# Cross-attention and expert layer on one core: the second batch's rows prepared inside the loop, and another order of TensorE's work in a slot

**Profile.** How to read it: one execution, slowest core, us unless ns; L and a number is a source line. 1 busy time by engine, 2 the same in 40 slices (tenths; PEclk the granted TensorE clock), 3 DMA queues, 4 the chain that set the end, 5 groups by cost and what they waited for, 6 DMA issues and landing times.

```text
span 498.6 us, 7077 instructions
## 1 busy us (share of the span) xinstructions
PE 461.5 (93%) x2540; PEld 287.5 (58%) x2540; DVE 413.4 (83%) x678; ACT 234.1 (47%) x320; POOL 151.8 (30%) x174
## 2 busy tenths in 40 slices
PE   0267879999999999999999999999999999999997
PEld 0256545555555655455555656455555556988875
DVE  5999988878898897988898798979897765678876
ACT  1555726456454745555564646456454441612000
POOL 4658940506233232505142232406132200000000
PEclk9999789999999999999999999999999999999999
DMA  8904023314331332334134224214132900000011
GB/s 191 259 26 43 1 28 79 33 33 44 95 47 26 55 79 42 33 95 44 27 40 107 42 23 104 31 35 45 30 42 37 274 23 22 23 0 1 2 42 42
DMA packets 36273, 28.00 MB, mean 56 GB/s; under 512 B 16744, under 2 KB 30064, under 8 KB 36240
## 3 DMA queue, kind: packets, MB, share of 16 engines
q0 software_dynamic: 6320, 8.53, 16.4%
q1 hardware_dynamic: 29920, 19.03, 13.0%
HBM read 17.98 MB, written 1.11 MB: 38 GB/s over the span
## 4 chain that ended last, share of the span: by engine, by line
PE 86%; DVE 10%; DMA 1%; issue 1%; ACT 0%; SPq 0%; DVEq 0%
PE psum L983 24%; PE psum L970 19%; PE psum L931 10%; PE psum L954 9%; PE psum L1110 9%; PE psum L914 4%; PE psum L1019 3%; PE psum L992 3%; PE psum L1026 2%; DVE probs L588 2%; DVE bn L578 2%; DMA attn_T<-in_ctx_dram 1%; DVE var L585 1%; DVE probs L684 1%; PE psum L1134 1%
## 5 line engine op out<-in xcount | busy, mean ns | idle before, releaser
L350 POOL DMA_DIRECT2D k_rot<-k_sin x128 | 115.9, 1421 | 227.5 <-DVE k_rot L653 227.5
L467 ACT ACTIVATE probs<-psum 128x1024 f32<-128x1024 f32 x128 | 127.9, 1027 | 78.2 <-PE psum L970 77.8
L983 PE MATMUL psum<-probs,v_sb 128*64 128x512 f32 x512 | 124.4, 606 | 0.1
L684 DVE TENSOR_SCALAR probs<-probs 128x1024 f32<-128x1024 f32 x128 | 89.0, 701 | 42.0 <-ACT probs L467 41.9
L692 DVE TENSOR_TENSOR psum_acc<-psum_acc,probs 128x1024 f32<-128x1024 f32 x96 | 118.1, 1230 | 3.3
L983 PEld LDWEIGHTS psum<-probs,v_sb 128*64 128x64 f32 x512 | 31.2, 136 | 53.6 <-issue 39.1
L970 PE MATMUL psum<-q_hi,k_hi 64*128 64x512 f32 x256 | 58.2, 451 | 0.3 <-ACT probs L467 0.3
L970 PEld LDWEIGHTS psum<-q_hi,k_hi 64*128 64x128 f32 x256 | 24.3, 186 | 54.7 <-issue 49.0
L970 PE MATMUL psum<-q_lo,k_hi 64*128 64x512 f32 x256 | 51.2, 395 | 0.0
L970 PE MATMUL psum<-q_hi,k_lo 64*128 64x512 f32 x256 | 50.9, 392 | 0.0
L448 ACT CAST k_hi<-k_rot 128x512 fp32r<-128x512 f32 x32 | 19.8, 620 | 46.7 <-DMA k_rot<-k_sin 46.7
(11 more groups left out here) (139 smaller groups left out, 701.8 us busy)
## 6 DMA issues: line engine op xcount, KB each, us to landing
k_rot<-k_sin POOLq DMA_DIRECT2D x128, 64.0 KB, 3.3
rden_b<-rden_scratch SPq DMA_DIRECT2D x32, 128.0 KB, 2.8
attn_T<-in_ctx_dram SPq DMA_DIRECT2D x4, 512.0 KB, 6.9
wqk_raw<-in_L_xattn_Wq_dram SPq DMA_DIRECT2D x8, 256.0 KB, 3.3
wqk_raw<-in_L_xattn_Wkv_dram SPq DMA_DIRECT2D x8, 256.0 KB, 3.6
wv_raw<-in_L_xattn_Wkv_dram SPq DMA_DIRECT2D x8, 256.0 KB, 3.7
W_nat<-in_L_ffn_W_dram SPq DMA_DIRECT2D x1, 2048.0 KB, 12.5
x_sb<-in_x_dram SPq DMA_DIRECT2D x2, 512.0 KB, 4.7
```

The costliest lines, as they stand in the source:

```text
L350: pool.dma_start(k_rot[to, half, :], k_sin[of, half, :], accum_op=ALU.add).then_inc(k_swapped[half], 16)
L467: nc.scalar.activation(probs[:, c % P_SLOTS, :, :], scores[c % 2], ACT.Exp, scale=SCALE).then_inc(exp_done, 1)
L684: nc.vector.tensor_scalar(chunk(c), chunk(c), E_MIN, E_MAX, ALU.max, ALU.min).then_inc(clipped, 1)
L983: last = nc.tensor.matmul(o_ps[head_rows(h), :], v_sb[:, u // 2 % 2, j, at + h * DHEAD:at + (h + 1) * DHEAD], probs[:, c % P_SLOTS, h, :], ...
```

**Starting point.**

| what | before |
|---|---|
| median of 3 runs | 501.87 us |
| profiled execution, its own time | 500.61 us |
| its span in the profile | 498.6 us |
| TensorE (PE) busy | 461.5 us, 93% |
| VectorE (DVE) busy | 413.4 us, 83% |
| ScalarE (ACT) busy | 234.1 us, 47% |
| GpSimd (POOL) busy | 151.8 us, 30% |
| chain that ended last, PE / DVE | 86% / 10% |

**Task.**

```python
# x: (2, 512, 256); ctx_1024: (2, 1024, 256); 16 heads of 64; 8 experts of 256 x 256
lat = layer_norm(_layernorm(x), ln_lat_g, ln_lat_b)          # x is normalised twice
ctx = layer_norm(ctx_1024, ln_ctx_g, ln_ctx_b)
q = heads(lat @ Wq)                                           # 2, 16, 512, 64
k, v = heads(split(ctx @ Wkv))                                # 2, 16, 1024, 64
k = concat([k1 * cos - k2 * sin, k2 * cos + k1 * sin])        # apply_rope
attn = softmax(clip(q @ k.T * 64 ** -0.5, -11, 11))
x = x + (attn @ v) @ Wo + bo
x = x + moe(_layernorm(x), wg, W, b)                          # top-1 of 8 experts, 128 tokens each
```

**Change tried.** Before the loop only the first batch's three blocks of 512 rows (ctx, x, ctx) are measured, normalised, turned, scaled and split, with the work of each engine in a listed order; each block's normalisation is divided between ScalarE and VectorE. The two normalisations of x become one, with a variance term that holds both. The second batch's three blocks are measured in units 0 to 2, their inverse roots made in unit 3 on VectorE, and the blocks normalised, turned and scaled in units 4 to 6 through the bank of the denominators. TensorE's slot becomes scores, values, projections instead of scores, projections, values. Unit 0's swapped key terms are moved by plain DMAs and added by VectorE. The low parts are all made on VectorE, the first weights' split moves from GpSimd to ScalarE and VectorE, cos and sin are loaded once and spread by ScalarE, 56 transposes of the identity are put between TensorE's first work, and the bias is added to x by an accumulating DMA in unit 6.

```diff
+            def keep_busy(count):
+                for n in range(count):
+                    nc.tensor.transpose(piece_bank(0)[:, n % 4 * PART:(n % 4 + 1) * PART], ident[:, :], ident[:, :])
...
-            for g in range(TURNS):
-                turn_rows(0, g)
+            keep_busy(24)
             for n in range(4):
                 turn_cs(n)
-            pe.wait_ge(turned_low, TURNS)
-            project_q(0)
-            project_k(0, 0)
-            project_k(0, 1)
-            for p in range(V_PIECES):
-                turn_rows(1, p)
-                project_v(0, p)
-            for g in range(CTX_TURNS, TURNS):
-                turn_rows(1, g)
-            pe.wait_ge(turned_full, TURNS + CTX_TURNS)
+            keep_busy(16)
+            for g in range(2):
+                turn_rows(g)
+            keep_busy(16)
+            project_k(0, 0)
+            for g in range(2, 4):
+                turn_rows(g)
+            project_q(0)
             score(0)
             score(1)
+            project_v(0, 0)
+            project_v(0, 1)
+            for g in range(4, TURNS):
+                turn_rows(g)
+            project_k(0, 1)
+            project_v(0, 2)
+            project_v(0, 3)
 
             for u in range(UNITS):
                 w, group = u + 1, u // 2 + 1
...
                     if c + 2 < ST * UNITS:
                         score(c + 2)
                         score(c + 3)
+                    weigh_values(c)
+                    weigh_values(c + 1)
+                    if jj == 0 and u > 0:
+                        sum_probs(u - 1)
                     if w < UNITS:
                         if jj == 0:
                             project_k(w, 0)
...
                     if jj >= 2 and group < GROUPS:
                         project_v(group, 2 * (u % 2) + jj - 2)
-                    weigh_values(c)
-                    weigh_values(c + 1)
-                    if jj == 0 and u > 0:
-                        sum_probs(u - 1)
+                    if jj >= 2 and PREPARE < u <= PREPARE + BLOCKS // BATCH:
+                        turn_rows(TURNS + 2 * (u - PREPARE - 1) + jj - 2)
...
+            def turn_rows(g):
+                n, k = divmod(g, KT)
+                _, normed = rows_of(n)
+                pe.wait_ge(act_normed, n + 1)
+                if g < TURNS:
+                    pe.wait_ge(dve_normed, n + 1)
+                    if TURN_BANKS[g] in CS_BANKS:
+                        pe.wait_ge(cs_copied, CS_BANKS.index(TURN_BANKS[g]) + 1)
                 else:
+                    pe.wait_ge(den_copied, PREPARE + 1 + (g - TURNS) // 2)
+                    if g % 2:
+                        pe.wait_ge(turned_full, g)
...
@@ ScalarE, in the loop
+                    if jj == 0 and PREPARE + 1 < u <= PREPARE + 1 + BLOCKS // BATCH:
+                        scale_turned(TURNS + 2 * (u - PREPARE - 2) + 1)
...
+                    if PREPARE < u <= PREPARE + BLOCKS // BATCH and jj < 2:
+                        n = BLOCKS // BATCH + u - PREPARE - 1
+                        last = normalise_rows(n, range(2 * jj, 2 * jj + 2))
...
                     if jj >= 2 and group < GROUPS:
                         copy_v(group, 2 * (u % 2) + jj - 2)
+                    if jj == 3 and PREPARE < u <= PREPARE + BLOCKS // BATCH:
+                        scale_turned(TURNS + 2 * (u - PREPARE - 1))
...
@@ VectorE, before the loop and in it
-            x_stats(0)
-            ctx_stats(0)
-            normalise_rows(0)
-            stats_again(0)
-            normalise_x_again(0)
-            x_stats(1)
-            ctx_stats(1)
-            normalise_rows(1)
+            measure_rows(0)
+            prepare_rows(0)
+            measure_rows(1)
+            low_qk_weights(0)
+            low_turned(0)
+            low_turned(1)
+            prepare_rows(1)
             dve.wait_ge(cs_copied, 4)
+            rope_terms(0, 0)
+            measure_rows(2)
+            low_turned(2)
+            low_turned(3)
+            sum_first(0)
+            low_v_weights(0)
+            low_k(0, 0)
             low_q(0)
-            rope_terms(0, 0)
+            prepare_rows(2)
+            clip_and_sum(0)
+            low_turned(4)
+            low_turned(5)
+            clip_and_sum(1)
             rope_terms(0, 1)
-            stats_again(1)
-            normalise_x_again(1)
-            low_k(0, 0)
+            sum_first(1)
             low_k(0, 1)
...
+                    if jj == 3 and PREPARE < u <= PREPARE + BLOCKS // BATCH:
+                        low_turned(TURNS + 2 * (u - PREPARE - 1))
+                    if u < BLOCKS // BATCH and jj >= 2:
+                        n = BLOCKS // BATCH + u
+                        rows, _ = rows_of(n)
+                        if jj == 2:
+                            dve.wait_ge(rows_loaded[n], 16)
+                            block_stats(n, rows, range(0, 2))
+                        else:
+                            block_means(n, block_stats(n, rows, range(2, NTB)))
+                    if u == PREPARE and jj == 3:
+                        inverse_std(slice(BLOCKS // BATCH, BLOCKS))
+                        shift_rows(slice(BLOCKS // BATCH, BLOCKS))
...
@@ GpSimd
+                if w == PAIRS - 1:
+                    pool.wait_ge(act_normed, BLOCKS - 1)
+                    pool.dma_start(x_sb[:, :, :], bo.rearrange("(o n) -> o n", o=1).unsqueeze(1).broadcast_to([PART, NT, DIM]),
+                                   accum_op=ALU.add).then_inc(bias_added, 16)
```

More of the change, by code:

```diff
@@ L106, in xattn_moe_kernel @@
         lng = sb("lng", [PART, 4, KT])
-        bo_b = sb("bo_b", [PART, DIM])
+        sign = sb("sign", [PART, 1])
+        warm = sb("warm", [PART, 2])
         wg_sb = sb("wg_sb", [PART, KT, E])
         b_sb = sb("b_sb", [E, DIM])
[L110 to L118, removed]
+        bn = sb("bn", [PART, BLOCKS + 2, NTB, 6])
+        mv = sb("mv", [PART, BLOCKS + 2, NTB, 2])
+        var = sb("var", [PART, BLOCKS + 2, NTB])
+        std = sb("std", [PART, BLOCKS // BATCH, NTB])
+        root = sb("root", [PART, BLOCKS // BATCH, NTB])
+        half_ = sb("half", [PART, BLOCKS // BATCH, NTB])
+        step_ = sb("step", [PART, BLOCKS // BATCH, NTB])
+        rstd = sb("rstd", [PART, BLOCKS + 2, NTB])
+        shift = sb("shift", [PART, BLOCKS, NTB])
         ones_b = sb("ones_b", [PART, PART], BF16)
@@ L196, in xattn_moe_kernel, with rows_of, turned_of, turn_bank @@
         ffn_done, ffn_added, out_stored = sem("ffn_done"), sem("ffn_added"), sem("out_stored")
-        TURNS = KT * (ST // 4 + 1)
-        CTX_TURNS = KT * (ST // 4)
-        LAST_TURNS = TURNS - CTX_TURNS
+        TURNS = KT * BLOCKS // BATCH
         TURN_BANKS = (0, 1, 2, 3, 6, 7)
+        CS_BANKS = (6, 7, 2, 3)
         V_PIECES = ST // 2
[L204 to L212, removed]
+        def rows_of(n):
+            b_, i = divmod(n, BLOCKS // BATCH)
+            if i == 1:
+                return x_sb[:, b_ * NTB:(b_ + 1) * NTB, :], x_n[b_]
+            tiles = slice(4 * (i // 2), 4 * (i // 2) + 4)
+            return ctx_n[b_][:, tiles, :], ctx_n[b_][:, tiles, :]
+        def turned_of(g):
+            n, k = divmod(g, KT)
+            b_, i = divmod(n, BLOCKS // BATCH)
+            if i == 1:
+                cols = slice(b_ * N, (b_ + 1) * N)
+                return xT_h[:, k, cols], xT_l[:, k, cols], 0
+            cols = slice((b_ * ST + 4 * (i // 2)) * PART, (b_ * ST + 4 * (i // 2) + 4) * PART)
+            return ctxT_h[:, k, cols], ctxT_l[:, k, cols], 2
+        def turn_bank(g):
+            return psum[:, TURN_BANKS[g], :] if g < TURNS else den_ps
+        def turn_copy(g):
+            return full[:, g % 4, :] if g < TURNS else turn_buf[:, g % 2, :]
         def head_rows(h):
@@ L273, in spread_sums, with load_rows, swap_first @@
                                  scratch[u % 2:u % 2 + 1, h * N:(h + 1) * N].broadcast_to([DHEAD, N])).then_inc(rden_spread, 16)
[L275 to L285, removed]
+            def load_rows(n):
+                b_, i = divmod(n, BLOCKS // BATCH)
+                t0 = b_ * NTB if i == 1 else b_ * ST + 4 * (i // 2)
+                sp.dma_start(rows_of(n)[0], (x_v if i == 1 else ctx_v)[:, t0:t0 + 4, :]).then_inc(rows_loaded[n], 16)
+            def swap_first(half):
+                sp.wait_ge(k_terms, 2 * (half + 1))
+                for r in range(4):
+                    to, of = slice(32 * r, 32 * r + 32), slice(32 * (r ^ 1), 32 * (r ^ 1) + 32)
+                    sp.dma_start(k_swap[to, half, :], k_sin[of, half, :]).then_inc(swapped_first[half], 16)
+            for n in range(BLOCKS // BATCH):
+                load_rows(n)
+            load_v(0)
+            for n in range(BLOCKS // BATCH, BLOCKS):
+                load_rows(n)
             sp.dma_start(wg_sb[:, :, :], wg_v).then_inc(tail_loaded, 16)
@@ L288, in _ @@
             load_qk(1)
+            swap_first(0)
             load_v(1)
+            swap_first(1)
             for u in range(UNITS):
@@ L337, in _ @@
```

(186 more changed lines are left out.)

218 lines of the change are left out of this document (81 added, 137 removed).

**Forecast.** TensorE was taken to bound the loop, so only the start could shrink: 17 us less 3, 5 and 2 is 7, plus 3 for x, 10 us off 501.9. Forecast 492 us, 483 to 501 in 8 of 10 cases.

**After the run.** New time over old: 1.0196, so slower.

The changed kernel takes 511.55 us (median of 4 runs, 509.97 to 512.35), the kernel before beside it 501.4 us (499.78 to 502.83). The ratio is 1.0196 (95% interval 1.0154 to 1.0238): 2% slower, where 492 us and a range of 483 to 501 us had been forecast. The profiled execution took 510.85 us, its span is 509.0 us against 498.6.

What follows compares the result with a forecast made beforehand.

Steps and rivals of the forecast that it cites:

- The start's gain: Before the loop: taking the second batch off the start, plus one x normalisation less, was put at 20 us.
- the turns and their holes: In the loop: the second batch's transposes on TensorE, about 3 us, and three waits between turns, about 5 us.
- the measuring: Units 0 to 3: row statistics need 2 to 3 us of VectorE each, about what it has free; 2 us allowed.
- TensorE bounds the loop: From about 70 us on TensorE is the limit, so moving other engines' work can't shorten the loop; only the start can shrink.
- The start gains 17 us: Start: 26.7 us of second-batch statistics leave the path, 6.5 and 3 us return, leaving about 17 us.
- 3 more by one normalisation of x the less: Start, first batch: the doubled x normalisation goes, for another 3 us.
- 6.5 for the projections of the first values: Start: four value pieces of 1.63 us each no longer hide behind the second batch, returning 6.5 us.
- 3 for the late swap of the second half of the keys: Start: the late DMA swap, no longer hidden behind the second batch, returns 3 us.
- The 24 transposes that turn the second batch's rows: In the loop: eight transposes take 1.04 us, so 24 cost about 3 us of busy TensorE.
- A hole of 1.6 us three times: In the loop: both turns share one bank, so TensorE waits for ScalarE's scaling, about 5 us in all.
- The end stays: Tail of the kernel: it is TensorE's own work and was forecast to stay unchanged.
- The strongest way to the other side: Rival, loop: clips get one projection less of time; 1 us waits in 16 units give about 507 us; slower 0.12.

**Why the prediction was wrong.**

The change moved time off the start, as forecast, but won there 7.7 us instead of 20 (by the end of unit 3, the first four of 16 pairs of heads), and the units behind it lost 18.1 us instead of 10. **The main cause of the slowdown is two parts of the change beside the moved rows: the values ahead of the projections in a slot, and the bias as one 1 MB accumulating DMA in unit 6. With both undone and the second batch still prepared in the loop, the kernel takes 496.39 us, 0.9917 of the time before; with both it takes 511.55 us, 1.0196 of it.** With the order alone undone it takes 501.9 us, with the bias alone cut into pieces 508.91 us: the order is the larger part. (A unit is one pair of heads of one batch; its four slots handle two chunks of keys each.)

So two steps of the forecast failed. The start's gain was put at 20 us and is 12 short of it. And the loop's sum had a price for the turns and their holes (8 us; units 4 to 6 lose 9.5) and for the measuring (2 us; it cost nothing), but none for the new order in the last two units (5.8 us) and none for the bias (2.8 us in units 7 and 8).

Point by point:

- *TensorE bounds the loop.* Right. Every unit without a disturbance takes 22.47 us before, after and in all six experiments.
- *The start gains 17 us, and 3 more by one normalisation of x the less.* The mechanism is right, the size is not: the first four units end 7.7 us sooner (6 to 10.5 by the executions of kernels with the same lists ahead of the loop). Both terms failed. The forecast took 29.7 us off the way to the first clip, VectorE's first work on the scores: 26.7 us that the second batch's statistics stood in the chain of waits, and the 3. That clip starts 23.3 us sooner, at 33.35 us where it was 56.60. And of this 9.5 us were to come back, 6.5 for the projections of the first values and 3 for the late swap of the second half of the keys; but from the first clip to the first weighing of values it is now 19.3 us where it was 4.4, so 14.9 us came back. That leaves 8.3 us at the first values. The first values in the timeline of the kernel before, and the first clip in that of the kernel after:

```profile
60.97 1.94 PE L983 MATMUL psum<-probs,v_sb 128*64 128x512 f32 x8
```

```profile
33.35 0.70 DVE L721 TENSOR_SCALAR probs<-probs 128x1024 f32<-128x1024 f32 x1 [1.42 <-ACT probs L483]
```

  What took the place of the second batch ahead of the first clip was not settled; the swap of the first half of the first keys, from its issue at 21.78 us to its landing at 25.70, now stands in the chain. Between the first scores (30.51 us) and the first values (52.63 us) lie 22.1 us, as this part of the chain of waits of the kernel after shows:

```profile
30.51 2.09 PE psum L1033 x12
32.60 4.13 PE psum L1015 x24
36.73 0.87 PE psum L944 x8
37.60 4.58 issue
42.19 2.92 PE psum L986 x6
...
48.26 1.97 DMA probs<-k_sin
...
51.51 1.07 ACT v_sb L448 x2
52.58 0.04 issue
52.63 3.31 PE psum L1048 x8
```

  I had counted the work of this stretch and not the handovers: 4.58 us without TensorE while ScalarE scales two turns among exponentials and value copies, then a key projection, its rotation and the swap one after the other, and value copies behind the wait for the swap. Behind this hole TensorE is also slow: the six matmuls of a key projection at 42.19 take 2.92 us where they take 1.59 in a later slot, at a granted clock of 0.50 between 42.2 and 45 us, which is 1.2 GHz. How the 22 us divide among these was not settled: with the last two value copies put ahead of the late keys in ScalarE's list the first values started at 50.54 us, but the kernel took 510.02 us, within the spread of the changed kernel.
- *The 24 transposes that turn the second batch's rows cost 3 us in the loop.* Right: with the old slot order units 5 and 6 take 23.64 us against 22.47, so 1.17 us a unit, 3.5 us in three.
- *A hole of 1.6 us three times ahead of a block's second turn, which waits for ScalarE to scale the first, 5 us.* Right: 1.45 us each and 0.47 us more ahead of the next values, 5.8 us in all. What the step took for granted is that they belong to the turns; they belong to the slot order. With the old order alone put back they are gone.
- *The measuring of rows in units 0 to 3 costs 2 us.* It costs nothing that shows: units 1 to 3 take 22.47 us each in both kernels. VectorE had the room: it is busy for 63.0 of their 67.4 us, where it was 57.6.
- *The end stays.* From the last unit's sum on it does, 77.34 and 77.36 us. But units 14 and 15 lose 5.8 us. The last key swap lands late in both kernels, beside the loads of 1 and 2 MB of weights: ScalarE waits 4.68 us for it before and 5.77 after, where it waits 2.0 us for the one ahead of it. The copy of the outputs stands behind this wait in ScalarE's list, and the last unit's first values need that copy. Before, a 3.72 us output projection stood ahead of the values and covered the wait; now TensorE has a hole of 4.81 us. With the new slot order alone on the old kernel the loss is there in full: 506.79 us, ratio 1.0124, with 52.90 us in the last two units where the kernel before has 46.85. Whether the loads make the swap late was not tried.
- *Left out of the sum: the bias.* It was described as a detail of the change, and has no price in the forecast. It takes 20.2 us to land, and the key swap and the spread of the sums wait beside it. Cut into eight pieces, it lets units 7 and 8 fall from 47.69 to 44.63 us, and the kernel takes 508.91 us. With the old slot order the pieces are worth more: 496.39 us in place of 501.9. So the DMA can hide gains made before it: removing only the holes at the turns, by a scaling earlier in ScalarE's list, won 4.8 us in units 4 to 6 and lost 3.5 in units 7 and 8. That this is because TensorE then met the same DMA earlier fits the times, and no run shows it by itself. The losses of units 4 to 8 don't add up one by one: 12.3 us over the kernel before with both, 11.2 with the old order alone, 9.2 with the pieces alone, 3.5 with both.
- *The strongest way to the other side: the clips have less time, 1 us in each of 16 units, about 507 us.* (16 us on 492 are 508 already.) The time was near by luck: the part of the change was the right one, but not the mechanism, as no undisturbed unit got longer. The order costs only where something late, an output copy behind a DMA or a scaling behind a copy, stands directly ahead of TensorE with nothing to cover it.

**What to carry to other kernels.**

In an in-order engine's list, the piece of work between a producer and its late consumer is a cover; before reordering, look at each special unit (first, last, those with extra work) for what the moved piece used to cover, since a steady unit shows no difference. Price every DMA of a change by its landing time in the queue where it runs and by what shares the DMA engines, also one that seems incidental. When several stalls lie in a row, removing one can move the time to the next, so undo them together before saying what a change is worth.

**What the runs showed of the hardware.**

- An accumulating DMA of 1 MB, one row of 1 KB spread to 128 partitions and 8 tiles, took 20.2 us to land, while the pieces of 128 KB took 4.9 us (median of eight in the kernel with the bias alone cut). Beside the large one, spreads on another queue took 6.4 us instead of 2.8. The Trainium skill, page DMA: Bandwidth & Descriptors, section "Queues, rings and completion order", says that each DMA engine takes turns between the queues that have work for it, a packet at a time; that two queues slow each other here agrees with it.
- A hole in TensorE can cost more than its length. After the hole of 4.81 us in the last unit the eight value matmuls took 3.34 us instead of 1.94, at a granted clock of 0.55; in the kernel before with the new order, 3.68 us at 0.50 after 4.17 us. After the hole of 1.00 us in the changed kernel with the old order they took 1.94. The stretches of the kernel after, the hole and what follows:

```profile
399.30:404.10 4.80, 0.02 (x2) 0.01 (x1) 0.92 (x2) 1.18 (x3) 0.00 (x0) 0.95 0.93 265
404.10:407.30 3.20, 3.17 (x9) 1.13 (x11) 2.45 (x4) 1.77 (x2) 0.00 (x0) 0.55 0.20 71
407.30:412.00 4.70, 4.70 (x24) 3.20 (x20) 2.07 (x3) 0.00 (x0) 0.00 (x0) 1.00 0.02 8
```

  The fall shows in the stretch behind the hole, not in it. The Trainium skill, page TensorE: Matmul & The Clock Gate, Part 1, says that the throttled clock is the default and activity releases it; the 0.55 behind the hole and the 1.00 behind that agree. The 56 transposes of the identity in the first 14 us, where the granted clock is 1.00, did not keep it up through the later holes of the start: it is 0.76 between 20 and 30 us.
